# A column term added to the residual tiles by GpSimd, from a ring of six, in place of a correcting matmul per output tile

## What was changed

The correcting matmul of every tile goes. Once per chunk a matmul with ones (`spread_columns`) spreads the term over all partitions in PSUM, ScalarE copies it, scaled, to SBUF (`spread_shift`), and GpSimd adds it to each residual tile before VectorE adds the product. The residual ring has six slots in the first layer, of which two lie in `misc`. The loops of TensorE, ScalarE and VectorE over the halves of a chunk are written out.

```diff
+SLOTS = I + 2
...
+        def resid_at(k):
+            slot = slot_of(k)
+            return resid[:, slot] if slot < I else misc[:, (slot - I + 2) * N:(slot - I + 3) * N]
...
+            def load_ahead(k):
+                if k + SLOTS - 1 < I * H1:
+                    load_resid(k + SLOTS - 1)
+                elif k + I - 1 >= I * H1:
+                    load_resid(k + I - 1)
...
-            pool.wait_ge(amax_ready, 1)
-            pool.partition_all_reduce(gmax, amax, P, bass.bass_isa.ReduceOp.max).then_inc(gmax_ready, 1)
+            for k in range(I * H1):
+                if k == 2 * RT:
+                    pool.wait_ge(amax_ready, 1)
+                    pool.partition_all_reduce(gmax, amax, P, bass.bass_isa.ReduceOp.max).then_inc(gmax_ready, 1)
+                pool.wait_ge(spread_ready, k // RT + 1)
+                pool.wait_ge(resid_loaded[slot_of(k)], 16 * (loads_before(k) + 1))
+                pool.tensor_tensor(resid_at(k), resid_at(k), shift_f, ALU.add).then_inc(resid_shifted, 1)
...
             def shift_rows(s):
                 act.wait_ge(colsum_done, s + 1)
+                if s > 0:
+                    act.wait_ge(resid_shifted, RT * s)
                 act.activation(shift, psC[:, :], ACT.Copy, scale=d1c)
                 act.activation(shift_f, psC[:, :], ACT.Copy, scale=d1c).then_inc(shift_high, 1)
+
+            def spread_shift(s):
+                act.wait_ge(spread_done, s + 1)
+                act.activation(shift_f, psC[:, :], ACT.Copy, scale=s12).then_inc(spread_ready, 1)
...
                     ctx_step(0)
+                    if j == 0:
+                        spread_shift(s)
                     if s in (1, 2):
                         transposed_x(h + 2, 0, 1)
...
             def finish_x1(h, i):
-                dve.wait_ge(resid_loaded[i], h * 16 + 16)
-                dve.wait_ge(acc_ready, h * I + (i + 1))
-                STT(resid[:, i], acc[i][:, :], s12, resid[:, i], ALU.mult, ALU.add).then_inc(tile_done, 1)
+                k = h * I + i
+                dve.wait_ge(resid_shifted, k + 1)
+                dve.wait_ge(acc_ready, k + 1)
+                STT(resid_at(k), acc[i][:, :], s12, resid_at(k), ALU.mult, ALU.add).then_inc(tile_done, 1)
...
             def sum_slices(s, q0, q1):
                 if s > 0:
-                    pe.wait_ge(shift_ready, s)
+                    pe.wait_ge(spread_ready, s)
...
-            def finish1(i, s, r):
+            def spread_columns(s):
                 pe.wait_ge(shift_ready, s + 1)
-                nc.tensor.matmul(acc[i][:, :], ones_h[:, :], shift, start=False, stop=True).then_inc(acc_ready, 1)
...
+                nc.tensor.matmul(psC[:, :], ones_h[:, :], shift, start=True, stop=True).then_inc(spread_done, 1)
...
                 slices1(i, s, j * I + i, range(T))
-                if i > 0:
-                    if i == 1:
-                        finish1(0, s, j * I)
-                    finish1(i, s, j * I + i)
+                if (j, i) == (0, 1):
+                    spread_columns(s)
+                if s % NC == 0:
+                    sum_rows(s, j * I + i)
...
-                if s in (1, 2, B * NC - 1):
-                    for j in range(2):
-                        step(j)
-                else:
-                    with pe.Fori(0, 2) as j:
-                        step(j)
+                for j in range(2):
+                    step(j)
```

More of the change, by code:

```diff
@@ L28, with loads_before, slot_of @@
 OUT_TILES = [(y, c) for c in range(NC) for y in range(I)] + [(y, c) for y in range(I, NT) for c in range(NC)]
+def loads_before(k):
+    if k < I * H1:
+        return k // SLOTS
+    n = k - I * H1
+    return (I * H1 - n % I + SLOTS - 1) // SLOTS + n // I
+def slot_of(k):
+    return k % SLOTS if k < I * H1 else (k - I * H1) % I
 def build(nc, x, ctx, s1, z1, s2, z2, wq, wn, bias, out):
@@ L155, in build @@
         x_loaded = [sem(f"x_loaded{j}") for j in range(4)]
-        resid_loaded = [sem(f"resid_loaded{i}") for i in range(I)]
-        stored = [sem(f"stored{i}") for i in range(I)]
+        resid_loaded = [sem(f"resid_loaded{i}") for i in range(SLOTS)]
+        stored = [sem(f"stored{i}") for i in range(SLOTS)]
         y0_loaded = [sem(f"y0_loaded{i}") for i in range(I)]
@@ L175, in build @@
         shift_ready = sem("shift_ready")
+        spread_done = sem("spread_done")
+        spread_ready = sem("spread_ready")
+        resid_shifted = sem("resid_shifted")
         xstat_link = sem("xstat_link")
@@ L211, in _, with load_resid, store_x1 @@
         def _(sp):
[L212 to L215, removed]
+            def load_resid(k):
+                slot = slot_of(k)
+                if k < I * H1:
+                    s, r = k // RT, k % RT
+                    n, c = RT * (s // NC) + r, s % NC
                     src = x_rows[n * P:(n + 1) * P, c * N:(c + 1) * N]
                 else:
[L218 to L234, removed]
+                    y, c = OUT_TILES[k - I * H1]
+                    src = x1_rows[y * P:(y + 1) * P, c * N:(c + 1) * N]
+                if loads_before(k) > 0:
+                    sp.wait_ge(stored[slot], 16 * loads_before(k))
+                sp.dma_start(resid_at(k), src).then_inc(resid_loaded[slot], 16)
+            def load_ahead(k):
[3 more added lines that the diff above has]
+                    load_resid(k + I - 1)
+            def store_x1(k):
+                s, r = k // RT, k % RT
+                n, c = RT * (s // NC) + r, s % NC
+                sp.wait_ge(tile_done, k + 1)
+                sp.dma_start(x1_rows[n * P:(n + 1) * P, c * N:(c + 1) * N], resid_at(k)).then_inc(stored[slot_of(k)], 16)
             def load_y0(i):
@@ L238, in load_y0 @@
                     sp.wait_ge(acc_ready, RT * NC)
-                    for n in range(I):
-                        sp.wait_ge(stored[n], 16 * RT)
+                    for k in range(RT * NC - SLOTS, RT * NC):
+                        sp.wait_ge(stored[slot_of(k)], 16 * (loads_before(k) + 1))
                 sp.dma_start(y0_in[:, i], x1_rows[i * P:(i + 1) * P, :]).then_inc(y0_loaded[i], 16)
@@ L289, in _ @@
             first_x(5)
-            load_resid(0, 0)
-            load_resid(0, 1)
+            load_resid(0)
+            load_resid(1)
             first_x(6)
@@ L295, in _ @@
             first_ctx(5, 3)
-            load_resid(0, 2)
+            load_resid(2)
+            load_resid(3)
             sp.dma_start(norms_all.rearrange("p (o k) -> p o k", k=D // GROUP), wn_chunks).then_inc(normsall_loaded, 16)
+            load_resid(SLOTS - 2)
             for h in range(H1):
@@ L301, in _ @@
                 for i in range(I):
-                    store_x1(h, i)
-                    load_ahead(h, i)
+                    store_x1(I * h + i)
+                    load_ahead(I * h + i)
                     if i % 2 == 1 and h in (2 * NC, 2 * NC + 1):
@@ L310, in _ @@
                         sp.dma_start(bias_0, bias[0:N].partition_broadcast(P)).then_inc(bias0_loaded, 16)
-            sp.wait_ge(acc_ready, I * H1)
+            for slot in range(I, SLOTS):
+                sp.wait_ge(stored[slot], 16 * (loads_before(I * H1 - 1) - (slot > (I * H1 - 1) % SLOTS) + 1))
             sp.dma_start(misc[:, :], bias.partition_broadcast(P)).then_inc(bias_loaded, 16)
@@ L316, in load_x1_tile @@
                 sp.dma_start(y_in[y % 2], x1_rows[y * P:(y + 1) * P, :]).then_inc(x1_loaded[y % 2], 16)
[L318 to L323, removed]
             def store_out(n):
@@ L328, in store_out @@
                 sp.wait_ge(tile_done, k + 1)
-                sp.dma_start(out_rows[y * P:(y + 1) * P, c * N:(c + 1) * N], resid[:, k % I]).then_inc(
-                    stored[k % I], 16)
+                sp.dma_start(out_rows[y * P:(y + 1) * P, c * N:(c + 1) * N], resid_at(k)).then_inc(
+                    stored[slot_of(k)], 16)
             for n, (y, c) in enumerate(OUT_TILES):
@@ L342, in _ @@
                 if n + I - 1 < len(OUT_TILES):
-                    load_resid2(n + I - 1)
+                    load_resid(I * H1 + n + I - 1)
                 if (y, c) == (0, NC - 1):
@@ L350, in _ @@
             for i in range(I):
-                sp.wait_ge(stored[i], 16 * (H1 + G * NC))
+                sp.wait_ge(stored[i], 16 * (loads_before(I * H1 + i) + G * NC))
         @block.gpsimd
@@ L489, in _ @@
             transposed_x(1, 1, 0)
+            spread_shift(0)
             round_x(2, 0, 4)
@@ L538, in step @@
                         weights_high(n, 0, n * 2, wf)
-                if s in (1, 2, B * NC - 2):
-                    for j in range(2):
-                        step(j)
-                else:
-                    with act.Fori(0, 2) as j:
-                        step(j)
+                for j in range(2):
+                    step(j)
             shift_rows(B * NC - 1)
@@ L550, in _ @@
             transpose_y(0, 0)
+            spread_shift(B * NC - 1)
             y_high(0, 2)
@@ L907, in residual @@
             def residual(h, i, n, bias_part):
```

(27 more changed lines are left out.)

## The computation

```python
def fake_quant(x, scale, zp):
    q = jnp.clip(jnp.round(x / scale + zp), 0.0, 255.0)
    return (q - zp) * scale

def xattn(x1, x2):
    return jnp.matmul(fake_quant(x1, x1_scale, x1_zp), fake_quant(x2, x2_scale, x2_zp))

x = x + xattn(layernorm(x), ctx)
w = block_dequantize_3bit(weight_q3, weight_norm)          # (2048, 2048)
x = x + jnp.einsum('bsi,oi->bso', layernorm(x), w) + bias
```

## Where the time went without the edit

| | |
|---|---|
| median of three executions | 993.24 us (991.13 to 993.98) |
| the profiled execution | 993.68 us |
| its span | 991.9 us |
| TensorE (PE) busy | 947.1 us, 95% |
| VectorE (DVE) busy | 504.9 us, 51% |
| ScalarE (ACT) busy | 241.7 us, 24% |
| GpSimd (POOL) busy | 2.0 us, 0% |
| mean granted TensorE clock | 0.991 |

### Profiler output for the unedited kernel

How to read it: one execution, slowest core, us unless ns; L and a number is a source line. 1 busy time by engine, 2 the same in 40 slices (tenths; PEclk the granted TensorE clock), 3 DMA queues, 4 the chain that set the end, 5 groups by cost and what they waited for, 6 DMA issues and landing times.

```text
span 991.9 us, 12404 instructions
## 1 busy us (share of the span) xinstructions
PE 947.1 (95%) x4912; PEld 441.1 (44%) x4912; DVE 504.9 (51%) x938; ACT 241.7 (24%) x158; POOL 2.0 (0%) x10
## 2 busy tenths in 40 slices
PE   0799999999989889999999999999999999999998
PEld 0354554444434344444444444444444444444443
DVE  5877844547775979787542515325153251531111
ACT  4787773332533222221201101011010110100000
POOL 0000000000000000000000000000000000000000
PEclk9999999999999989999999999999999999999999
DMA  8999988899769621134634525244252442423210
GB/s 314 333 363 325 332 271 274 270 357 313 252 148 214 164 80 43 43 76 137 163 107 124 108 73 149 55 122 96 88 144 56 119 107 82 104 51 79 63 42 32
DMA packets 131607, 155.48 MB, mean 157 GB/s; under 512 B 76016, under 2 KB 78064, under 8 KB 127344
## 3 DMA queue, kind: packets, MB, share of 16 engines
q1 hardware_dynamic: 50352, 102.52, 33.9%
q10 hardware_dynamic: 81216, 52.43, 19.5%
HBM read 104.60 MB, written 33.55 MB: 139 GB/s over the span
## 4 chain that ended last, share of the span: by engine, by line
PE 82%; DVE 7%; DMA 4%; issue 3%; ACT 3%; SPq 0%; ACTq 0%; DVEq 0%
PE acc L1040 21%; PE acc L1041 21%; PE acc L1042 21%; PE acc L1010 15%; ACT full L392 1%; DVE bn_x L602 1%; DMA yT<-in_ctx 1%; ACT full L400 1%; PE acc L1015 1%; DMA scratch<-in_L_ffn_bias 1%; DVE W L737 1%; DMA W<-in_x 1%; DMA scratch<-in_L_ffn_weight_norm 1%; PE psC L1003 1%; DVE W L751 1%
## 5 line engine op out<-in xcount | busy, mean ns | idle before, releaser
L1040 PE MATMUL acc<-W,yT 128*128 128x512 f16 x1024 | 388.9, 380 | 0.0
L1041 PE MATMUL acc<-W,yT 128*128 128x512 f16 x1024 | 388.7, 380 | 0.0
L1042 PE MATMUL acc<-W,yT 128*128 128x512 f16 x1024 | 388.6, 379 | 0.0
L1010 PE MATMUL acc<-W 128*128 128x512 f16 x1024 | 235.1, 385 | 0.0
L915 DVE SCALAR_TENSOR_TENSOR resid<-acc,drv,resid 128x512 f32<-128x512 f32 x64 | 48.1, 752 | 355.0 <-PE acc L1042 354.3
L1042 PEld LDWEIGHTS acc<-W,yT 128*128 128x128 f16 x1024 | 100.3, 98 | 121.3 <-issue 0.8
L1040 PEld LDWEIGHTS acc<-W,yT 128*128 128x128 f16 x1024 | 100.3, 98 | 121.0 <-issue 0.8
L1041 PEld LDWEIGHTS acc<-W,yT 128*128 128x128 f16 x1024 | 100.3, 98 | 120.9 <-issue 0.6
L1010 PEld LDWEIGHTS acc<-W 128*128 128x128 f16 (+1 forms) x1024 | 99.3, 99 | 121.4 <-issue 9.6
L392 ACT ACTIVATE full<-yT,par,drv 128x2048 int16<-128x2048 f32 x32 | 66.9, 2090 | 46.6 <-DVE W L636 34.8
L652 DVE SCALAR_TENSOR_TENSOR resid<-acc,drv,resid 128x512 f32<-128x512 f32 x64 | 47.6, 747 | 58.3 <-PE acc L1015 41.2
(11 more groups left out here) (119 smaller groups left out, 454.3 us busy)
## 6 DMA issues: line engine op xcount, KB each, us to landing
yT<-in_ctx ACTq DMA_DIRECT2D x26, 1024.0 KB, 8.5
resid<-in_x SPq DMA_DIRECT2D x64, 256.0 KB, 6.2
x_scratch<-resid SPq DMA_DIRECT2D x64, 256.0 KB, 6.2
resid<-x_scratch SPq DMA_DIRECT2D x64, 256.0 KB, 3.8
out<-resid SPq DMA_DIRECT2D x64, 256.0 KB, 2.3
W<-in_x SPq DMA_DIRECT2D x8, 1024.0 KB, 9.5
W<-in_x ACTq DMA_DIRECT2D x8, 1024.0 KB, 8.0
yT<-in_ctx SPq DMA_DIRECT2D x6, 1024.0 KB, 13.6
```

The source lines that it names most:

```text
L1010: nc.tensor.matmul(acc[i][:, :], u1T_rows(s // NC, r, None)[:, t * P:(t + 1) * P], u2[:, s % 2, t, :], start=(t == 0), stop=False)
L1040: nc.tensor.matmul(acc[bank][:, :], yh, wh, start=(t == 0), stop=False)
L1041: nc.tensor.matmul(acc[bank][:, :], yh, wl, start=False, stop=False)
L1042: last = nc.tensor.matmul(acc[bank][:, :], yl, wh, start=False, stop=(t == T - 1))
```

## Expected

The prediction took TensorE to set the pace for most of the first stage's 64 residual tiles. Saving 12.1 us there less 4 us given back in chunks 1 and 2 left 8: about 985 us, range 978 to 991 us.

## On the chip

Run time went up by 0.75%.

The changed kernel takes 1000.1 us (median of five runs, 999.45 to 1002.89) against 993.41 us beside it: 1.0075 times the time before, interval 1.0051 to 1.0098. It is slower by about 7 us, where 8 us of gain were forecast.

A forecast was written before the change was run, and what follows sets the result against it.

The forecast's parts named there:

- 8 us of gain: Whole kernel: 12.1 us saved on TensorE less some 4 us given back in chunks 1 and 2.
- what the correcting matmul cost: First stage, TensorE: 64 correcting matmuls out, 8 back, 56 x 0.216 us is 12.1 us saved.
- the forecast time: Whole kernel: about 985 us, range 978 to 991 us.
- what is added lies mostly beside the path: First stage: ScalarE's spread once per chunk; GpSimd's add, at two or three times 0.747 us, within 3.67 us per tile.
- a late first tile: Each chunk's first tile ends about 2 us later, but its accumulator is wanted four tiles on.
- The danger: GpSimd and VectorE collide in SBUF: adds over 3.7 us, 24 us lost over eight chunks, about 1009 us; slower overall 0.07.
- ScalarE's order: Chunks 1 and 2: ScalarE's wait for the spread delays TensorE's next transpose about 2 us each, some 4 us lost.

The follow-up runs named there:

- all three edits: Changed kernel with one-column GpSimd adds, no all-reduce in GpSimd's queue (weight scale from each partition's own maximum), and ScalarE's order changed in chunks 1, 2 and 7: 985.81 us.

## Afterwards

### Why the prediction was wrong

**The main cause.** GpSimd's 512-column adds hold VectorE up. The first layer runs in eight chunks, counted from 0. While four adds ran back to back at the head of chunk 1, VectorE's operations of 0.16 us lasted 1.2 us each, one per add, and the layer norm chain on which the next tiles hang came 5 us late. With the adds cut to one column, and every wait kept, the kernel took 988.3 us instead of 1000.1 us; with wide adds put back into a spare place that no tile waits for, it took 996.1 us, although VectorE's waits for GpSimd did not grow (36.3 us in all, 39.4 us without them). The kernel before takes about 994 us, so the adds' width makes the difference between 6 us of gain and 7 us of loss.

Part of the loss comes through TensorE's clock. Where TensorE stood for the late chains, the granted clock fell to 1.2 GHz, so that its mean over chunks 1 to 7 was 0.95 and not 0.99. By an estimate from the traces that is some 7 of the 15.7 us by which these chunks grew.

The Trainium skill, SBUF — State Buffer, "Who interferes with whom", says that a VectorE instruction with two inputs in SBUF and a GpSimd instruction that reads SBUF block each other, the later one until the earlier is done. The traces agree with it on both halves: the small operations with two SBUF inputs ended within 0.05 us of the add they met, and the finishing operation, whose product comes from PSUM, kept its mean (744 ns after, 747 before); 27 of the 64 began while an add was under way and took 726 to 752 ns. Held too were operations with one input tensor: VectorE's conversions of 2048 columns grew from 0.75 us in the mean to 0.83 and 0.88 us.

**Right: what the correcting matmul cost.** 0.216 us each, 56 of them net, 12.1 us. Chunks 3, 4 and 5, where TensorE alone sets the pace, are 1.5 us shorter each, seven matmuls' worth. With one-column adds, no all-reduce on GpSimd and ScalarE's copies of the transposed x put ahead of its copy of the spread term, chunks 1 to 5 all are. But even that kernel, 985.8 us, reached the forecast time by another sum: up to the second layer it gained 1.2 us, and 8.4 us came from the second layer.

**The step that failed: "what is added lies mostly beside the path".** It compared the add's own time with the time of a tile. That comparison held: 1.27 us at the median, 3.5 us per tile. But it left out what the add does to another engine's instructions meanwhile. Two engines were taken as independent because their queues are. In chunks 1 and 6 TensorE hangs on a chain of VectorE and ScalarE (at the end of chunk 6 it waited 7.9 us for VectorE's last conversion), and behind the spread term the adds wait in a row: their tiles were loaded long since, and the term lets four go at once in chunk 1 and three in chunk 6. When the wait for the term was taken away and the same number of wide adds ran mostly singly, the kernel took 993.2 us, 7 us less; that edit also removed most of VectorE's waits and shortened the adds to 1.04 us, so that the row does the harm is argued and not shown.

The same step judged a late first tile by its accumulator, which is wanted only four tiles on. But what stands behind that tile in VectorE's program is late too. In chunk 6 the tile came 2.9 us later than before even with one-column adds, and the chunk was 2.9 us longer, as TensorE waited for VectorE's last conversion at its end.

**The danger was named with the wrong condition.** The prediction's way to a slower kernel was that GpSimd and VectorE hold each other up so that an add takes over 3.7 us, 24 us lost in eight chunks. One add of 64 grew so long (4.57 us). What grew were VectorE's small operations, to seven times their length, and the loss was largest in chunks 1 and 6, 5.3 and 7.8 us; chunks 3, 4 and 5 lost nothing.

**ScalarE's order: the wait right, its price not visible.** TensorE's transposes in chunks 1 and 2 did wait 1.8 us for the copies behind the spread term. Giving back 4 us was forecast; with the order mended there and in chunk 7 the kernel took 999.4 us, 0.7 us less than 1000.1. In chunk 2 other waits took the place of this one, 1.94 us for VectorE's tile behind the all-reduce and 1.42 us at a later transpose, so the price is not visible by itself.

**Not seen: the queue of GpSimd.** In the kernel before, an all-reduce of 0.76 us ended GpSimd's work. Now 48 adds follow it, the first 11.2 us later, and VectorE stood 9.6 us. Without it the kernel took 1000.8 us, no less. Chunk 2 was 1.7 us shorter there, but that was the clock: the same 48 matmuls took 10.52 us instead of 12.20 us.

**Not seen: the second layer gains.** From its first matmul to the end it took 678.5 us before and 670.1 us after, and 670.1 to 670.6 us in every run with the six slots. Before, the last tile of the first layer waited 6.6 us for its residual to be loaded, and VectorE began on the second layer's weights 7.0 us behind TensorE's start of that layer; afterwards it is 1.3 us. TensorE waited 5.2 us for VectorE in that layer before, and not at all after. The ring of six fits this, but it was not tried alone, so the credit is argued and not shown. Without these 8.4 us the profiled span would have grown by 16 us and not by 8.

**Open.** The stretch from chunk 7 to the second layer is 4.6 us longer after the change and still 3.1 us longer with all three edits; of its parts only ScalarE's order was tried alone (3.1 us in one profile). By an estimate from the traces, TensorE's busy time at 1.2 GHz in that stretch (10.6 us after, 6.4 us with the three edits, 3.4 us before) accounts for 3.6 and 1.5 us; the rest is not explained.

### What to carry to other kernels

Before work is moved to an idle GpSimd, look at what VectorE runs at the same time: here short operations in a dependent chain lost up to one whole GpSimd instruction each. If the move must be, it is worth trying to let the instructions run singly, spread over time, and not in a row behind one late signal at the place where VectorE is wanted most. And take the cost of a wait from a run without it: some 40 us of VectorE's waits for GpSimd were in the trace of a kernel that was faster than the one before, and of them 2.9 us in one chunk counted. Before a gain in one stretch is put down to an edit, compare the granted clock there: 1.7 us that seemed to be the all-reduce's were the clock's.

### What the runs showed of the hardware

- A GpSimd add of 128 x 512 fp32 took 1.27 us at the median when it ran freely, 1.7 times VectorE's 0.75 us for a like operation. Beside VectorE's wide operations it could take much longer: one took 4.57 us while a 128 x 2048 operation of VectorE took 4.53 us instead of 3.62 us.
- TensorE's granted clock fell to 1.2 GHz in waits of TensorE of 1.7 to 7.9 us or right behind them, five times in chunks 1 to 7 after the change. But the same wait of 1.78 us in chunk 2 was followed by a fall in the changed kernel and by none in the kernel without the all-reduce.
- The row of the all-reduce shows 0.76 us (0.38 us in one kernel), but GpSimd's next instruction began 10.9 to 12.0 us behind it in each of the five kernels in which adds follow one. The row of such an instruction says little of how long it keeps the queue. The Trainium skill, GPSIMD Engine Reference, "Instruction dispatch", tells of about 6 us for the first call of freshly loaded code, with no instruction visible; these gaps are about twice that, and what fills them was not tried.
